# Second cross attention: the last part in three steps of four key chunks, and three PSUM banks for its maxima

## The chip, the cores and the metric

The kernel runs on all 8 cores of one Trainium2 chip. Each core takes 2 of the 16 batch items and computes both decoder layers for them; the cores exchange nothing. The time is the device time in microseconds of the slowest core, and several executions give a median.

## What is computed

Two transformer layers follow each other: self attention, cross attention to a context of 1500 rows, and a feed-forward block. The change lies in the cross attention of the second layer (16 heads of 8 dimensions, 56 query rows, 1500 key rows for each batch item):

```python
h = _layernorm(x, ln2_w, ln2_b)
q = (h @ q_w + q_b).reshape(B, T, H, HD).transpose(0, 2, 1, 3)
k = (enc @ k_w + k_b).reshape(B, S, H, HD).transpose(0, 2, 1, 3)
v = (enc @ v_w + v_b).reshape(B, S, H, HD).transpose(0, 2, 1, 3)
attn = jnp.einsum('bhtd,bhsd->bhts', q, k) * scale
attn = jnp.where(enc_mask[:, None, None, :], neg, attn)
attn = jax.nn.softmax(attn, axis=-1)
ca = jnp.einsum('bhts,bhsd->bhtd', attn, v).transpose(0, 2, 1, 3).reshape(B, T, C)
x = x + ca @ out_w + out_b
```

## The kernel before

Every engine has its own instruction stream, written out by hand, and semaphores order the engines among each other. The 1500 keys are 12 chunks of 125. The work of the second cross attention is cut into three parts (`u`): part 0 holds 12 heads of batch item 0, part 1 the same 12 heads of item 1, part 2 the last 4 heads of both items. Four row tiles of 32 partitions lie side by side in TensorE, each with 3 heads (parts 0 and 1) or 2 heads (part 2), `TILE_HEADS`. A part has 4 steps of 3 chunks, so there are 12 steps `p`: 0 to 3, 4 to 7 and 8 to 11.

A step goes through three engines:

- TensorE, `scores1_step_pe` (L1192): for each chunk four matmuls, one for each row tile, into PSUM banks 2 to 5, with 168 or 112 columns for a chunk. It waits for the exponentials of the step before, because they read the same four banks. Each of these fp32 matmuls stands in the trace as two passes, so a step of 12 matmuls has 24 rows.
- ScalarE, `exp_step_act` (L636): one ACTIVATE over all four banks into `pT`, of which there are two buffers. The last step is cut in two, two chunks (L638) and the last chunk (L639), which signals `last_p`.
- TensorE, `value_step_pe` (L674): probabilities times values, summed over all steps of a part in one bank, `VALUE_SUMS = (6, 7, 6)`. The matmuls of step p - 1 are issued after the scores of step p.

`cross1_pe` sets the order on TensorE; `cross1_act` and `cross1_dve` set it on ScalarE and VectorE. After the last step of part 0, ScalarE copies bank 6 into `o_sb` (L718, signal `ca1.o`), and after that of part 1 bank 7.

The scores of a part are shifted by a maximum for each row, which has to be known before the part begins. So while part 1 runs, TensorE also computes the 12 pieces of maxima for part 2 (L1063, `maxima1_slot_pe`; 112 x 500, two pieces in a slot, side by side in the two halves of the array). VectorE reduces each piece to one column (L1097) and signals `ca1.free`. `SLOTS_AT` puts two slots each into steps 4, 5 and 6: one between the scores and the values, one behind the values. `MAXIMA_BANKS[2] = (0, 1)`: the pieces of part 2 take banks 0 and 1 in turn, so each waits for the reduction of the piece two before it:

```python
g, banks = pieces(1, u) + i, len(MAXIMA_BANKS[u])
...
pe.wait_ge(*upto("ca1.free", max(pieces(1, u), g - banks + 1)))
```

When all are reduced, VectorE forms the negated maxima (L1131), TensorE multiplies them out (`shift1_pe`, L1138, in step 7 ahead of the values of step 6), VectorE adds them to the queries (L1170), and the scores of step 8 may start.

`pick_pe(0)` (L767, four full-size matmuls, eight rows) gathers the results of parts 0 and 1 out of `o_sb`. `PICKS_AT = 2 * STEPS + 2` places it at the end of step 10. After the last values, VectorE and ScalarE copy the sums of part 2 (L726), `pick_pe(1)` gathers them, and the projection, the layer norm and the feed-forward block end the kernel.

Of the kernel before, what the change touches and what calls it, by code (L numbers as in the profile page):

```python
# [23 lines left out]
ACT = mybir.ActivationFunctionType  # L24
# [3 lines left out]
B, S, T = 2, 56, 1500  # L28
# [8 lines left out]
KP = 125  # L37
NC = T // KP
# [32 lines left out]
PARTS = B + 1  # L71
ROW_TILES, TILE_ROWS = 4, 32
TILE_HEADS = (3, 3, 2)
PART_AT = (0, 2 * 3 * S, 4 * 3 * S, 4 * 3 * S + 4 * S)
MASK_ROW = 25
STEP_CHUNKS = 3
STEPS = NC // STEP_CHUNKS
SCORE_BANK = 2
VALUE_SUMS = (6, 7, 6)
PICKS_AT = 2 * STEPS + 2  # L80
# [23 lines left out]
def pieces(layer, u):  # L104

    return sum(maxima(layer, k) + 1 for k in range(u)) - (layer == 1 and u > 0)
# [23 lines left out]
def program(nc, a, out):  # L130
# [10 lines left out]
    def sem(name):  # L141
        name = run_of(name)[0]
        if name not in sems:
            sems[name] = ctx.enter_context(nc.semaphore(name.replace(".", "_")))
        return sems[name]

    def upto(name, value):

        shared, run = run_of(name)
        stage, _, what = shared.partition(".")  # L150
        return sem(name), value + run * FIRST.get(stage, {}).get(what, 1)

    with ctx:
# [465 lines left out]
        def exp_chunk_act(act, layer, g, scale):  # L619
# [3 lines left out]
                act.wait_ge(*upto("ca0.pv", g - DEPTH + 1))  # L623
            act.activation(pT[g % DEPTH], ps[0:KP, 2 + g % 3, 0:HS], ACT.Exp, scale=scale).then_inc(sem(n + ".p"), 1)  # L624

        def exp_step_act(act, p):

            u = p // STEPS
            cols_ = STEP_CHUNKS * TILE_HEADS[u] * S
            act.wait_ge(*upto("ca1.s", p + 1))  # L630
            if p >= 2:
                act.wait_ge(*upto("ca1.pv", p - 1))
            to = pT_step[p % 2][:, 0:ROW_TILES * cols_].rearrange("p (k r x) -> p r k x", k=STEP_CHUNKS, r=ROW_TILES)
            src = ps[0:KP, SCORE_BANK:SCORE_BANK + ROW_TILES, 0:cols_].rearrange("p r (k x) -> p r k x", k=STEP_CHUNKS)
            if p < PARTS * STEPS - 1:
                act.activation(to, src, ACT.Exp, scale=scale1).then_inc(sem("ca1.p"), 1)  # L636
                return
            act.activation(to[:, :, 0:2], src[:, :, 0:2], ACT.Exp, scale=scale1).then_inc(sem("ca1.p"), 1)  # L638
            act.activation(to[:, :, 2], src[:, :, 2], ACT.Exp, scale=scale1).then_inc(sem("last_p"), 1)  # L639

        def high_act(act, g):
            act.wait_ge(*upto("ca0.p", g + 1))
# [33 lines left out]

        def value_step_pe(pe, n):

            u, first = n // STEPS, n % STEPS * STEP_CHUNKS
            chunks, bank = range(first, first + STEP_CHUNKS), VALUE_SUMS[u]  # L680
            pe.wait_ge(*upto("ca1.p", n + 1))
            if u < B:
                pe.wait_ge(*upto("vals.done", NB * u + chunks[-1] // PB + 1))
            if n == 0:
                pe.wait_ge(*upto("vals.ones", 2))
            if n == 2 * STEPS:
                pe.wait_ge(*upto("ca1.o", 1))

            def probs_of(c, pair):
                at = ((c - first) * (6, 6, 4)[u] + pair) * QT  # L690
                return pT_step[n % 2][:, at:at + QT]

            for c in chunks:
                if u == B and c == NC - 1:
                    pe.wait_ge(*upto("last_p", 1))
                for t in range(4):
                    if u < B:
                        mm = value_pe(pe, bank, t, 0, u, c, t, probs_of(c, t), c == 0, False)
                    else:
                        mm = value_pe(pe, bank, t, 0, t // 2, c, 6 + t % 2, probs_of(c, t), c == 0, c == NC - 1)  # L700
            if n == STEPS - 2:
                shift1_pe(pe, 1)
            if u < B:
                for c in chunks:
                    for i in range(2):
                        mm = value_pe(pe, bank, 2 * (c % 2) + i, QT, u, c, 4 + i, probs_of(c, 4 + i), False, c >= NC - 2)
            mm.then_inc(sem("ca1.pv"), 1)
# [5 lines left out]
                     ps[0:ONE + 1, 6 + u % 2, 0:HS].rearrange("p (h s) -> p h s", s=S)).then_inc(sem("ca0.o"), 1)  # L713

        def output1_act(act, u):
            act.wait_ge(*upto("ca1.pv", STEPS * (u + 1)))
            if u < B:
                act.copy(o_sb[:, 0:4, u, 0:S], ps[:, VALUE_SUMS[u], 0:2 * QT].rearrange("p (h s) -> p h s", s=S)  # L718
                         ).then_inc(sem("ca1.o"), 1)
                return  # L720
            last_output(act, act.copy, 0, "ca1.o")

        def last_output(eng, copy, b, signal):
            eng.wait_ge(*upto("ca1.pv", PARTS * STEPS))
            eng.wait_ge(*upto("o_zero", 1))
            copy(o_sb[half(b), 4:6, b, 0:S], ps[half(b), VALUE_SUMS[B], 0:QT].rearrange("p (h s) -> p h s", s=S)  # L726
                 ).then_inc(sem(signal), 1)
# [140 lines left out]

        def cross1_pe(pe):

            for p in range(PARTS * STEPS):
                u, s = p // STEPS, p % STEPS
                scores1_step_pe(pe, p)
                if p == 0:
                    keep_clock_pe(pe, VALUE_SUMS[0], PAIR_CLOCK)
                maxima1_slot_pe(pe, slots_at(p)[0])
                if p == 0:
                    keep_clock_pe(pe, VALUE_SUMS[0], PAIR_CLOCK)
                if p == 2 * STEPS - 1:
                    shift1_pe(pe, 2)  # L880
                if p >= 1:
                    value_step_pe(pe, p - 1)
                maxima1_slot_pe(pe, slots_at(p)[1])
                if p == PICKS_AT:
                    pick_pe(pe, 0)
            value_step_pe(pe, PARTS * STEPS - 1)
            keep_clock_pe(pe, 3, 2)
            pick_pe(pe, 1)
            project_cross1_pe(pe)
# [23 lines left out]
            headsT_out(act.copy, act, 3, 1)  # L913

        def cross1_act(act):
            for p in range(PARTS * STEPS):
                exp_step_act(act, p)
                if p > 0 and p % STEPS == 0:
                    output1_act(act, p // STEPS - 1)
            output1_act(act, PARTS - 1)  # L920
# [18 lines left out]

        def cross1_dve(dve):  # L940
            maxima1_slot_dve(dve, 0)
            for p in range(PARTS * STEPS):
                u, s = p // STEPS, p % STEPS
                for slot in slots_at(p):
                    maxima1_slot_dve(dve, slot)
                if s == STEPS - 1 and u + 1 < PARTS:
                    shift1_dve(dve, u + 1)
            picked_dve(dve, 0)
            last_output(dve, dve.tensor_copy, 1, "last_o")
            picked_dve(dve, 1)  # L950
            headsT1_dve(dve)
# [113 lines left out]

        SLOTS_AT = ((1, 2), (3, 4), (5, 6), (None, None), (7, 8), (9, 10), (11, 12))
        SLOT_PIECES = ((), (3, 3, 2, 3, 2, 3, 2), (2,) * 6)
        MAXIMA_BANKS = ((), (0, 1, 7), (0, 1))

        def slots_at(p):  # L1070
            return SLOTS_AT[p] if p < len(SLOTS_AT) else (None, None)
# [1 line left out]
        def of_slot(slot):  # L1073

            u, k = (1, slot) if slot < len(SLOT_PIECES[1]) else (2, slot - len(SLOT_PIECES[1]))
            for i in range(sum(SLOT_PIECES[u][:k]), sum(SLOT_PIECES[u][:k + 1])):
                yield u, i, MAXIMA_BANKS[u][i % len(MAXIMA_BANKS[u])]

        def maxima1_slot_pe(pe, slot):

            if slot is None:
                return
            for u, i, bank in of_slot(slot):
                g, banks = pieces(1, u) + i, len(MAXIMA_BANKS[u])
                if i == 0:
                    pe.wait_ge(*upto("ca1.qr", u + 2))
                    pe.wait_ge(*upto("keys.r", NB * (u + 1)))
                pe.wait_ge(*upto("ca1.free", max(pieces(1, u), g - banks + 1)))
                maximum1_pe(pe, u, i, bank)

        def maxima1_slot_dve(dve, slot):
# [83 lines left out]

        def scores1_step_pe(pe, p):

            u, c = p // STEPS, p % STEPS * STEP_CHUNKS
            width = TILE_HEADS[u] * S
            if c == 0:  # L1180
                pe.wait_ge(*upto("keys.f", NB * (u + 1)))
                if u > 0:
                    pe.wait_ge(*upto("ca1.free", pieces(1, u + 1)))
            if p == 0:
                pe.wait_ge(*upto("first_shift.q", 2))
                pe.wait_ge(*upto("vals.done", 2 * NB))
            else:
                pe.wait_ge(*upto("ca1.p", p))
            for k in range(STEP_CHUNKS):
                keys = slice((c + k) * KP, (c + k + 1) * KP)  # L1190
                for r in range(ROW_TILES):
                    mm = pe.matmul(ps[0:KP, SCORE_BANK + r, k * width:(k + 1) * width], k_t[row_tile(r), u, keys],  # L1192
                                   part(q_full, u)[row_tile(r), r % 2 * width:(r % 2 + 1) * width],
                                   start=True, stop=True)
            mm.then_inc(sem("ca1.s"), 1)
# [610 lines left out]
```

## Time and profile before

| What | Value |
|---|---|
| median of 3 runs | 204.17 us (204.13 to 204.76) |
| the profiled execution: its own time | 204.47 us |
| the profiled execution: span of its slowest core (core 6) | 202.7 us |
| spans of the 8 cores in it | 200.7 to 202.7 us |
| TensorE busy | 185.9 us (92%) |
| VectorE, ScalarE busy | 113.8 us, 113.4 us (56% each) |
| granted TensorE clock, all cores | 1.000 |

The profile shows one execution on its slowest core, in microseconds from the start of its span. "PE" is TensorE's matmuls, "PEld" its weight loads, which run beside earlier matmuls; "DVE" is VectorE, "ACT" ScalarE. In a timeline row the first number is the start, the second how long the engine was busy in the group, and a bracket at the end gives the idle time ahead of it and what ended that. A line number is one of the kernel before, unless it is said to be one of the changed kernel.

### The profile page before, as it was taken

What the parts mean: (1) busy time and instruction counts of PE and PEld (TensorE: products, weight loads), DVE (VectorE), ACT (ScalarE), POOL (GpSimd) and SP (SyncE); (2) the same over time, 40 slices, a digit from 0 to 9 for tenths busy, and PEclk for the clock granted to TensorE, in tenths of its full rate; (3) what the DMA queues carried; (4) which work ended last, traced back from release to release, by engine and by line L of the source; (5) the groups of instructions that cost most, each with busy time, mean ns of one, the idle gap of its engine ahead of it and who ended that gap; (6) DMA issues with size and microseconds to landing.
All of it is one profiled execution on the core that took longest, in us unless ns stands there. A gap on an engine that the chain in (4) does not pass through costs nothing.

```text
span 202.7 us, 4100 instructions; the slowest of 8 cores (200.7 to 202.7 us)
## 1 busy us (share of the span) xinstructions
PE 185.9 (92%) x1690; PEld 151.9 (75%) x1690; DVE 113.8 (56%) x217; ACT 113.4 (56%) x190; POOL 60.2 (30%) x78
## 2 busy tenths in 40 slices
PE   0598979999999999999999999999999999998994
PEld 0585968768888878988887799688667677776793
DVE  4138866977865747573223235644897894760131
ACT  2026556668777777578798366442312547465522
POOL 6801047895314422422257154121400000000010
PEclk9999999999999999999999999999999999999999
DMA  5999990000000000000000000000000000000000
GB/s 86 292 316 323 229 301 21 6 0 0 2 0 3 0 0 0 3 0 0 0 0 5 0 0 0 3 0 0 3 2 0 3 3 0 3 3 3 3 0 13
DMA packets 3458, 8.25 MB, mean 41 GB/s; under 512 B 784, under 2 KB 1296, under 8 KB 3440
## 3 DMA queue, kind: packets, MB, share of 16 engines
q1 hardware_dynamic: 3296, 7.93, 13.8%
q8 instruction: 13, 0.21, 0.4%
q10 hardware_dynamic: 144, 0.07, 0.1%
q14 instruction: 5, 0.04, 0.1%
HBM read 7.92 MB, written 0.07 MB: 39 GB/s over the span
## 4 chain that ended last, share of the span: by engine, by line
PE 79%; DVE 10%; ACT 4%; DMA 3%; issue 2%; POOL 1%; SPq 0%; DVEq 0%; POOLq 0%
PE ps L1192 6%; PE ps L1063 5%; PE ps L609 5%; PE ps L616 5%; PE ps L667 5%; PE ps L610 5%; PE ps L669 5%; PE ps L668 4%; PE ps L674 4%; PE ps L528 3%; DMA sa_wq<-in_sa_wq 3%; PE ps L351 3%; PE ps L1263 3%; DVE pmax L548 3%; PE ps L1264 2%; PE ps L295 2%
## 5 line engine op out<-in xcount | busy, mean ns | idle before, releaser
L647 POOL TENSOR_TENSOR p_lo<-pT,p_hi 125x448 fp32r<-125x448 f32 x20 | 23.8, 1192 | 40.9 <-ACT p_hi L643 40.9
L624 ACT ACTIVATE pT<-ps 125x448 f32<-125x448 f32 x48 | 26.1, 544 | 13.6 <-PE ps L616 12.6
L636 ACT ACTIVATE pT<-ps 125x2016 f32<-125x2016 f32 (+1 forms) x11 | 18.7, 1699 | 17.5 <-PE ps L1192 17.5
L643 ACT CAST p_hi<-pT 125x448 fp32r<-125x448 f32 x48 | 27.2, 568 | 1.4
L555 DVE TENSOR_REDUCE pmax<-ps 128x1 f32<-128x500 f32 x30 | 19.9, 676 | 11.7 <-PE ps L528 11.6
L647 DVE TENSOR_TENSOR p_lo<-pT,p_hi 125x448 fp32r<-125x448 f32 x28 | 18.5, 659 | 12.3 <-ACT p_hi L643 11.9
L322 POOL TENSOR_TENSOR rstd<-var,neg_half 128x1 f32<-128x1 f32 x6 | 3.3, 557 | 73.8 <-DVE var L304 73.8
L1097 DVE TENSOR_REDUCE pmax<-ps 112x1 f32<-112x500 f32 x30 | 18.5, 672 | 4.7 <-PE ps L1063 4.6
L609 PE MATMUL ps<-q_lo,c_hi 96*125 96x448 f32 x48 | 18.2, 380 | 0.0
L667 PE MATMUL ps<-p_hi,cv_hi 125*97 125x448 f32 x48 | 17.8, 370 | 0.1
L616 PE MATMUL ps<-q_hi,c_hi 97*125 97x448 f32 x48 | 17.7, 369 | 0.0
L610 PE MATMUL ps<-q_hi,c_lo 96*125 96x448 f32 x48 | 17.6, 366 | 0.0
L669 PE MATMUL ps<-p_lo,cv_hi 125*97 125x448 f32 x48 | 17.5, 366 | 0.0
L668 PE MATMUL ps<-p_hi,cv_lo 125*97 125x448 f32 x48 | 17.5, 365 | 0.0
L1192 PE MATMUL ps<-q_bd,k_t 32*125 32x168 f32 (+1 forms) x288 | 12.8, 306 | 1.1 <-ACT pT L636 1.0
L1063 PE MATMUL ps<-k_r,q_r 64*112 64x500 f32 x48 | 13.1, 472 | 0.1
L1192 PEld LDWEIGHTS ps<-q_bd,k_t 32*125 32x125 f32 x288 | 10.1, 182 | 3.9 <-ACT pT L636 2.7
L674 PE MATMUL ps<-pT,vals 125*32 125x112 f32 x384 | 12.7, 263 | 0.3 <-ACT pT L638 0.3
L528 PE MATMUL ps<-c_hi,q_hi 96*128 96x500 f32 x30 | 11.5, 393 | 0.1
L674 PEld LDWEIGHTS ps<-pT,vals 125*32 125x32 f32 x384 | 9.4, 110 | 2.7 <-issue 1.4
L295 PE MATMUL ps<-idle 128*128 128x128 f32 x76 | 11.2, 282 | 0.0
L295 PEld LDWEIGHTS ps<-idle 128*128 128x128 f32 x76 | 9.9, 192 | 1.0 <-issue 0.7
(192 smaller groups left out, 364.8 us busy)
## 6 DMA issues: line engine op xcount, KB each, us to landing
ctxa<-in_ctx SPq DMA_DIRECT2D x2, 594.0 KB, 10.8
full<-in_full SPq DMA_DIRECT2D x1, 535.0 KB, 13.1
sa_wq<-in_sa_wq SPq DMA_DIRECT2D x1, 512.0 KB, 6.4
sa_wk<-in_sa_wk SPq DMA_DIRECT2D x1, 512.0 KB, 7.3
sa_wv<-in_sa_wv SPq DMA_DIRECT2D x1, 512.0 KB, 8.5
sa_wo<-in_sa_wo SPq DMA_DIRECT2D x1, 512.0 KB, 10.3
ca_wq<-in_ca_wq SPq DMA_DIRECT2D x1, 512.0 KB, 12.9
ca_wo<-in_ca_wo SPq DMA_DIRECT2D x1, 512.0 KB, 16.4
```

Source lines behind the costliest of these rows:

```text
L295: pe.matmul(ps[:, bank, 0:128], idle[:, :], idle[:, :], start=True, stop=True)
L609: pe.matmul(dst, c_hi[b][0:C, keys], unit(q_lo, u, C), start=True, stop=False)
L610: pe.matmul(dst, c_lo[b][:, keys], unit(q_hi, u, C), start=False, stop=False)
L616: pe.matmul(ps[0:KP, 2 + g % 3, 0:HS], c_hi[b][0:ONE + 1, keys], unit(q_hi, u, ONE + 1), start=False, stop=True).then_inc(sem(n + ".s"), 1)
L624: act.activation(pT[g % DEPTH], ps[0:KP, 2 + g % 3, 0:HS], ACT.Exp, scale=scale).then_inc(sem(n + ".p"), 1)
L643: act.copy(p_hi[g % DEPTH][:, :], pT[g % DEPTH][:, :]).then_inc(sem("ca0.ph"), 1)
L647: eng.tensor_tensor(p_lo[g % DEPTH][:, :], pT[g % DEPTH][:, :], p_hi[g % DEPTH][:, :].bitcast(F32), ALU.subtract).then_inc(sem("ca0" + sig ...
L667: pe.matmul(dst, cv_hi[b][:, c, :], high[:, :], start=(c == 0), stop=False)
L668: pe.matmul(dst, cv_lo[b][:, c, :], high[:, :], start=False, stop=False)
L669: pe.matmul(dst, cv_hi[b][:, c, :], lows[:, :], start=False, stop=(c == NC - 1)).then_inc(sem("ca0.pv"), 1)
L674: return pe.matmul(ps[TILE_COLS * t:TILE_COLS * (t + 1), bank, at:at + QT], vals[:, b, c, pair, :], probs_, start=start, stop=stop)
L1192: mm = pe.matmul(ps[0:KP, SCORE_BANK + r, k * width:(k + 1) * width], k_t[row_tile(r), u, keys], part(q_full, u)[row_tile(r), r % 2 * widt ...
```

## The change

Part 2 gets steps of four chunks: three of them, 8 to 10, in place of four. The ACTIVATE of the last step is cut into three chunks and one. `PICKS_AT` stays 10. The 12 pieces of maxima of part 2 get a bank each from a list: the first four stay in banks 0 and 1, and from the fifth on bank 6 joins, which waits once for `ca1.o` of part 0.

```diff
+LAST_CHUNKS = 4
+TOTAL_STEPS = 2 * STEPS + NC // LAST_CHUNKS
...
+        def step(p):
+
+            u = min(p // STEPS, B)
+            chunks = STEP_CHUNKS if u < B else LAST_CHUNKS
+            return u, (p - u * STEPS) * chunks, chunks
+
         def exp_step_act(act, p):
 
-            u = p // STEPS
-            cols_ = STEP_CHUNKS * TILE_HEADS[u] * S
+            u, first, chunks = step(p)
+            cols_ = chunks * TILE_HEADS[u] * S
...
-            if p < PARTS * STEPS - 1:
+            if p < TOTAL_STEPS - 1:
                 act.activation(to, src, ACT.Exp, scale=scale1).then_inc(sem("ca1.p"), 1)
                 return
-            act.activation(to[:, :, 0:2], src[:, :, 0:2], ACT.Exp, scale=scale1).then_inc(sem("ca1.p"), 1)
-            act.activation(to[:, :, 2], src[:, :, 2], ACT.Exp, scale=scale1).then_inc(sem("last_p"), 1)
+            act.activation(to[:, :, 0:chunks - 1], src[:, :, 0:chunks - 1], ACT.Exp, scale=scale1).then_inc(sem("ca1.p"), 1)
+            act.activation(to[:, :, chunks - 1], src[:, :, chunks - 1], ACT.Exp, scale=scale1).then_inc(sem("last_p"), 1)
...
-            u, first = n // STEPS, n % STEPS * STEP_CHUNKS
-            chunks, bank = range(first, first + STEP_CHUNKS), VALUE_SUMS[u]
+            u, first, count = step(n)
+            chunks, bank = range(first, first + count), VALUE_SUMS[u]
...
-            for p in range(PARTS * STEPS):
-                u, s = p // STEPS, p % STEPS
+            for p in range(TOTAL_STEPS):
                 scores1_step_pe(pe, p)
...
-        MAXIMA_BANKS = ((), (0, 1, 7), (0, 1))
+        MAXIMA_BANKS = ((), (0, 1, 7) * 6, (0, 1, 0, 1, 6, 0, 1, 6, 0, 1, 6, 0))
...
-                yield u, i, MAXIMA_BANKS[u][i % len(MAXIMA_BANKS[u])]
+                yield u, i, MAXIMA_BANKS[u][i]
...
-                g, banks = pieces(1, u) + i, len(MAXIMA_BANKS[u])
+                earlier = [k for k in range(i) if MAXIMA_BANKS[u][k] == bank]
...
-                pe.wait_ge(*upto("ca1.free", max(pieces(1, u), g - banks + 1)))
+                if bank == 6 and not earlier:
+                    pe.wait_ge(*upto("ca1.o", 1))
+                pe.wait_ge(*upto("ca1.free", pieces(1, u) + (earlier[-1] + 1 if earlier else 0)))
                 maximum1_pe(pe, u, i, bank)
...
-            u, c = p // STEPS, p % STEPS * STEP_CHUNKS
+            u, c, chunks = step(p)
...
-            for k in range(STEP_CHUNKS):
+            for k in range(chunks):
```

The other lines of the diff replace the count of steps, `PARTS * STEPS`, by `TOTAL_STEPS`.

On TensorE the end of part 2 stands as follows before, from the scores of step 10 on (L1192 scores, L674 values, L767 the pick; a row with a bracket waits for the semaphores that it names):

```order
L1192 MATMUL ps<-q_bd,k_t 125x112 [waits ca_p]
L1192 MATMUL ps<-q_bd,k_t 125x112 x11
L674 MATMUL ps<-pT1,vals 32x112 [waits ca_p]
L674 MATMUL ps<-pT1,vals 32x112 x11
L767 MATMUL ps<-full,o_sb 128x36 [waits ca_o]
...
L1192 MATMUL ps<-q_bd,k_t 125x112 [waits ca_p]
L1192 MATMUL ps<-q_bd,k_t 125x112 x11
L674 MATMUL ps<-pT0,vals 32x112 [waits ca_p]
L674 MATMUL ps<-pT0,vals 32x112 x11
L674 MATMUL ps<-pT1,vals 32x112 [waits ca_p]
```

and in the changed kernel (its own line numbers: L1201 scores, L682 values, L775 the pick), again from the scores of step 10 on:

```order
L1201 MATMUL ps<-q_bd,k_t 125x112 [waits ca_p]
L1201 MATMUL ps<-q_bd,k_t 125x112 x15
L682 MATMUL ps<-pT,vals 32x112 [waits ca_p]
L682 MATMUL ps<-pT,vals 32x112 x15
L775 MATMUL ps<-full,o_sb 128x36 [waits ca_o]
...
L682 MATMUL ps<-pT,vals 32x112 [waits ca_p]
L682 MATMUL ps<-pT,vals 32x112 x11
L682 MATMUL ps<-pT,vals 32x112 [waits last_p]
```

Step 10 is now the last one, so the pick, which before stood ahead of the last scores, stands between the values of the last step but one and those of the last.

On TensorE in step 5 of the changed kernel, the first slot of maxima behind the scores reads:

```order
L1201 MATMUL ps<-q_bd,k_t 125x168 [waits ca_p]
L1201 MATMUL ps<-q_bd,k_t 125x168 x11
L1070 MATMUL ps<-k_r,q_r 112x500 [waits ca_free,ca_o]
L1070 MATMUL ps<-k_r,q_r 112x500 [waits ca_free]
L682 MATMUL ps<-pT,vals 32x112 [waits vals_done,ca_p]
L682 MATMUL ps<-pT,vals 32x112 x17
L1070 MATMUL ps<-k_r,q_r 112x500 [waits ca_free] x2
```

The wait for `ca_o` at its first piece is new; no instruction of this stretch has changed its place. On ScalarE and VectorE the order is the one of before, with one step fewer.

## Rows read from the trace of the kernel before

**Rows 1.** The page: busy time by engine, granted clock, share of the chain by engine, one load group (busy us, mean ns).

```profile
PE 185.9 (92%) x1690; PEld 151.9 (75%) x1690; DVE 113.8 (56%) x217; ACT 113.4 (56%) x190; POOL 60.2 (30%) x78
...
PEclk9999999999999999999999999999999999999999
...
PE 79%; DVE 10%; ACT 4%; DMA 3%; issue 2%; POOL 1%; SPq 0%; DVEq 0%; POOLq 0%
...
L1192 PEld LDWEIGHTS ps<-q_bd,k_t 32*125 32x125 f32 x288 | 10.1, 182 | 3.9 <-ACT pT L636 2.7 <-issue 1.2
```

**Rows 2.** Busy time in step 9: length, five engines, clock, DMA share, GB/s.

```profile
184.49:186.82 2.33, 1.64 (x48) 1.28 (x48) 0.00 (x0) 1.48 (x2) 0.00 (x0) 1.00 0.03 7
```

**Rows 3.** Timeline of TensorE's weight loads, steps 5 and 6.

```profile
172.36 0.88 PEld L1192 LDWEIGHTS ps<-q_bd,k_t 32*125 32x125 f32 x24 [0.23 <-ACT pT L636]
173.43 0.21 PEld L1063 LDWEIGHTS ps<-k_r,q_r 64*112 64x112 f32 x2 [0.19 <-DVE pmax L1097]
173.87 0.91 PEld L674 LDWEIGHTS ps<-pT,vals 125*32 125x32 f32 x36 [0.23 <-issue]
174.95 0.48 PEld L1063 LDWEIGHTS ps<-k_r,q_r 64*112 64x112 f32 x2 [0.17 <-issue]
175.66 0.88 PEld L1192 LDWEIGHTS ps<-q_bd,k_t 32*125 32x125 f32 x24 [0.24 <-ACT pT L636]
...
178.28 0.45 PEld L1063 LDWEIGHTS ps<-k_r,q_r 64*112 64x112 f32 x2 [0.17 <-issue]
```

**Rows 4.** Timeline of ScalarE, the copy of part 0 and step 5.

```profile
172.00 0.34 ACT L718 COPY o_sb<-ps 128x224 f32<-128x224 f32 x1
173.56 1.85 ACT L636 ACTIVATE pT<-ps 125x2016 f32<-125x2016 f32 x1 [1.23 <-PE ps L1192]
```

**Rows 5.** Timeline of VectorE, steps 5 to 7.

```profile
173.94 1.26 DVE L1097 TENSOR_REDUCE pmax<-ps 112x1 f32<-112x500 f32 x2 [0.53 <-PE ps L1063]
...
178.79 1.26 DVE L1097 TENSOR_REDUCE pmax<-ps 112x1 f32<-112x500 f32 x2 [0.29 <-PE ps L1063]
180.09 0.25 DVE L1131 TENSOR_REDUCE n<-pmax 112x4 f32<-112x16 f32 x2
```

**Rows 6.** Timeline of TensorE's weight loads, steps 7 to 11.

```profile
181.02 0.91 PEld L674 LDWEIGHTS ps<-pT,vals 125*32 125x32 f32 x36
182.14 0.78 PEld L1192 LDWEIGHTS ps<-q_bd,k_t 32*125 32x125 f32 x24 [0.21 <-issue]
...
184.49 0.74 PEld L1192 LDWEIGHTS ps<-q_bd,k_t 32*125 32x125 f32 x24 [0.55 <-ACT pT L636]
...
186.82 0.74 PEld L1192 LDWEIGHTS ps<-q_bd,k_t 32*125 32x125 f32 x24 [0.94 <-ACT pT L636]
187.67 0.54 PEld L674 LDWEIGHTS ps<-pT,vals 125*32 125x32 f32 x24
188.39 0.97 PEld L767 LDWEIGHTS ps<-full,o_sb 128*128 128x128 f32 x8 [0.17 <-issue]
189.38 0.74 PEld L1192 LDWEIGHTS ps<-q_bd,k_t 32*125 32x125 f32 x24
...
191.34 0.59 PEld L674 LDWEIGHTS ps<-pT,vals 125*32 125x32 f32 x24 [0.56 <-ACT pT L638]
```

**Rows 7.** Timeline of ScalarE, the exponentials of steps 8 to 11.

```profile
183.15 1.29 ACT L636 ACTIVATE pT<-ps 125x1344 f32<-125x1344 f32 x1 [1.12 <-PE ps L1192]
...
185.48 1.29 ACT L636 ACTIVATE pT<-ps 125x1344 f32<-125x1344 f32 x1 [0.81 <-PE ps L1192]
187.81 1.29 ACT L636 ACTIVATE pT<-ps 125x1344 f32<-125x1344 f32 x1 [1.04 <-PE ps L1192]
190.37 0.92 ACT L638 ACTIVATE pT<-ps 125x896 f32<-125x896 f32 x1 [1.27 <-PE ps L1192]
191.19 0.54 ACT L639 ACTIVATE pT<-ps 125x448 f32<-125x448 f32 x1
```

**Rows 8.** Timeline of all engines, the copy behind the last values.

```profile
192.25 0.28 DVE L726 COPY o_sb<-ps 64x112 f32<-64x112 f32 x1 [2.23 <-PE ps L674]
```

More of the change, by code:

```diff
@@ L632, in exp_step_act @@
                 act.wait_ge(*upto("ca1.pv", p - 1))
-            to = pT_step[p % 2][:, 0:ROW_TILES * cols_].rearrange("p (k r x) -> p r k x", k=STEP_CHUNKS, r=ROW_TILES)
-            src = ps[0:KP, SCORE_BANK:SCORE_BANK + ROW_TILES, 0:cols_].rearrange("p r (k x) -> p r k x", k=STEP_CHUNKS)
-            if p < PARTS * STEPS - 1:
+            to = pT_step[p % 2][:, 0:ROW_TILES * cols_].rearrange("p (k r x) -> p r k x", k=chunks, r=ROW_TILES)
+            src = ps[0:KP, SCORE_BANK:SCORE_BANK + ROW_TILES, 0:cols_].rearrange("p r (k x) -> p r k x", k=chunks)
+            if p < TOTAL_STEPS - 1:
                 act.activation(to, src, ACT.Exp, scale=scale1).then_inc(sem("ca1.p"), 1)
                 return
-            act.activation(to[:, :, 0:2], src[:, :, 0:2], ACT.Exp, scale=scale1).then_inc(sem("ca1.p"), 1)
-            act.activation(to[:, :, 2], src[:, :, 2], ACT.Exp, scale=scale1).then_inc(sem("last_p"), 1)
+            act.activation(to[:, :, 0:chunks - 1], src[:, :, 0:chunks - 1], ACT.Exp, scale=scale1).then_inc(sem("ca1.p"), 1)
+            act.activation(to[:, :, chunks - 1], src[:, :, chunks - 1], ACT.Exp, scale=scale1).then_inc(sem("last_p"), 1)
         def high_act(act, g):
@@ L715, in output1_act @@
         def output1_act(act, u):
-            act.wait_ge(*upto("ca1.pv", STEPS * (u + 1)))
             if u < B:
+                act.wait_ge(*upto("ca1.pv", STEPS * (u + 1)))
                 act.copy(o_sb[:, 0:4, u, 0:S], ps[:, VALUE_SUMS[u], 0:2 * QT].rearrange("p (h s) -> p h s", s=S)
@@ L723, in last_output @@
         def last_output(eng, copy, b, signal):
-            eng.wait_ge(*upto("ca1.pv", PARTS * STEPS))
+            eng.wait_ge(*upto("ca1.pv", TOTAL_STEPS))
             eng.wait_ge(*upto("o_zero", 1))
@@ L885, in cross1_pe @@
                     pick_pe(pe, 0)
-            value_step_pe(pe, PARTS * STEPS - 1)
+            value_step_pe(pe, TOTAL_STEPS - 1)
             keep_clock_pe(pe, 3, 2)
@@ L915, in cross1_act @@
         def cross1_act(act):
-            for p in range(PARTS * STEPS):
+            for p in range(TOTAL_STEPS):
                 exp_step_act(act, p)
@@ L941, in cross1_dve @@
             maxima1_slot_dve(dve, 0)
-            for p in range(PARTS * STEPS):
+            for p in range(TOTAL_STEPS):
                 u, s = p // STEPS, p % STEPS
```

## The prediction

> **What bounds the kernel now.** I read the page first. TensorE is busy for 92% of the span, 79% of the chain that ended last lies on it, and its granted clock is the full one, the 2.4 GHz level, in every slice [rows 1]. So an edit pays where it shortens what TensorE waits for, or its own work on the chain. Then I read the timelines of TensorE, ScalarE and VectorE through steps 4 to 11, since the change touches nothing else.
>
> Two stretches differ in what ends last. In part 1 a step takes 3.30 us (scores at 172.36, the next at 175.66) and TensorE's order sets it [rows 3]. The exponentials of step 5 end at 173.56 + 1.85 = 175.41 [rows 4]. In part 2 the next scores start 0.05 us after the exponentials: 183.15 + 1.29 = 184.44 [rows 7], scores at 184.49 [rows 6]. By that the scores of step 6 could start at 175.46, and they start 0.20 later. What is late is the second slot of maxima. A slot whose banks are free takes 0.44 (173.43 to 173.87), but the one at 174.95 takes 0.71 up to the next scores [rows 3]: its second piece needs bank 1, whose earlier piece is the second of two reductions that run from 173.94 for 1.26 [rows 5].
>
> In part 2 ScalarE and TensorE take turns: scores, exponentials, scores. In step 9 TensorE is busy for 1.64 of 2.33 us [rows 2]. One place is different: the pick stands at 188.39 for 0.99 us and delays the last scores to 189.38 [rows 6], where the exponentials of step 10 (187.81 + 1.29 = 189.10 [rows 7]) would have let them start at 189.15. So the pick costs 0.23 now.
>
> **Part one of the change: the banks.** The first four pieces of part 2 keep their banks, so the stall in step 4 stays. In step 5 the fifth piece takes bank 6. Its new wait is for the copy of part 0, which ends at 172.34 [rows 4], while TensorE comes to the piece at 173.43 [rows 3]: 1.09 us to spare, so nothing queued behind it waits. In the second slots of steps 5 and 6 every bank has by then been reduced at least one reduction ago, so a slot takes 0.44 in place of 0.71. Step 5: TensorE would be ready at 174.95 + 0.44 = 175.39, the exponentials allow 175.46, so step 6 starts 0.20 earlier. Step 6 gains another 0.20, and step 7 starts 0.40 earlier.
>
> The second 0.20 doesn't reach part 2. The chain to step 8 starts at the last two pieces (loads at 178.28 [rows 3], 2.62 us behind the scores of step 6), goes through their reductions (178.79, 1.26), the negation (180.09) [rows 5], the shift products and the values of step 6 (181.02) to the scores at 182.14 [rows 6]. VectorE takes the two reductions one after the other, so a stalled second piece never delayed them. This chain moves with the start of step 6 alone: **-0.20 us** at the start of step 8. Bounds: nothing, if the chain is tied to something else, and -0.40, if all of it came through.
>
> **Part two: three steps of four chunks.** Prices of a fourth chunk:
>
> - Scores: the loads of a step take 0.74 for six groups of four, of which one load takes 0.18 [rows 1] (so groups are (0.74 - 0.18) / 5 = 0.11 apart). Two groups more are +0.22. In proportion it would be 0.85 / 3 = 0.28, from 186.82 to 187.67 [rows 6]. I take 0.22, since the 0.18 is paid once for a step; 0.28 is the high bound. From scores to exponentials it is now 184.49 to 185.48, 0.99 [rows 6, 7], so 1.21.
> - Exponentials: 1.29 us for 1344 columns [rows 7] and 1.85 for 2016 [rows 4] make 0.83 ns for a column; 1792 columns take 1.29 + 448 x 0.83 ns = 1.66. The high bound is a separate instruction for the fourth chunk, 1.29 + 0.54 = 1.83 [rows 7].
> - Values: a step takes 0.72 (187.67 to 188.39 [rows 6]). Its six groups of loads take 0.54, so 0.09 each; two more are +0.18, and I take 0.90. In proportion it would be 0.96.
>
> A cycle of part 2 is then 1.21 + 1.66 + 0.05 = 2.92 for four chunks, against 2.33 for three. Call the start of step 8 zero. Its scores take 0.02 longer than the others do (182.14 to 183.15), so step 9 starts at 2.94 and step 10, the last, at 5.86. There TensorE issues scores (0.85 + 0.22 = 1.07), the values of step 9 (0.90) and then the pick (0.99), and only then the last values: 5.86 + 2.96 = 8.82. Before, the last values started at 191.34 and the copy of their sums followed 0.91 later [rows 6, 8]; with 0.18 for two more groups it starts at 8.82 + 1.09 = 9.91. In the kernel before it is 192.25 - 182.14 = 10.11. So part 2 gives **-0.20 us**.
>
> What it could have given: the first three chunks of step 10 are through the exponentials at 5.86 + 1.21 + 1.29 + 0.05 = 8.41, and the pick holds the last values for another 0.41. The step saved is worth about 0.6; the pick, which is no longer ahead of scores but ahead of the last values, takes 0.41 of it. The split last chunk is ready by 8.41 + 0.54 = 8.95 [rows 7] and is needed only behind six groups of values, at 8.82 + 0.54 = 9.36, so it holds nothing. VectorE's two short operations behind the pick run while TensorE does the last values. Buffers: two are enough, since the values of step 8 end long before the exponentials of step 10. All that follows the copy is untouched, and so is ScalarE's copy of part 1 behind step 8.
>
> TensorE's longest pause in part 2 is now behind the values of step 8: 2.92 - 1.07 - 0.90 = 0.95 us. The same length stands in the trace ahead of step 10 (0.94 [rows 6]), with the clock granted in full [rows 1], so I price the clock at nothing. The Trainium skill, TensorE: Matmul & The Clock Gate, section "A second HAM failure mode: psum-queue depth-cycling", says that short pauses between groups of matmuls, as banks are taken in turn, can make the clock swing between its two levels; by it the sum would be that of rival D. The trace of before, with the same pause, shows no swing.
>
> **The sum.** -0.20 - 0.20 = -0.40 us. The profiled execution took 204.47 (span 202.7 and 1.8 around it), which would become 204.1; it lies 0.30 above the median of 204.17, from which the same step gives **203.8**. Unknown sizes: the banks between 0 and -0.40; scores +0.06 in three places (0.18), exponentials +0.17 in two (0.34), values +0.06 in two (0.12). The ends are -0.60 and +0.44, so 203.6 to 204.6.
>
> **The rivals.**
> - B, the pick finds room. If its matmuls slip in beside the values around them, the last values start at 8.41: -0.20 - 0.61 = -0.81, 203.4. For it: the weight loads run ahead of the matmuls. Against it: the slot of 0.99 in the trace is already measured between loads, and TensorE's order puts the pick ahead of the last values.
> - C, the banks give nothing, because the start of step 8 hangs on VectorE alone, or because the next wait of step 5 or 6 takes over: -0.20, 204.0. For it: the chain to step 8 leads through VectorE for 1.5 us. Against it: VectorE sits idle ahead of each pair of reductions, waiting for TensorE [rows 5].
> - D, the slower side: the clock falls to 1.2 GHz in the pause of step 9. From there the scores, values, pick and last values (1.07 + 0.90 + 0.99 + 0.90 = 3.9 us) would take twice as long: about +3.5 in all, 207.7. It decides where a pause is longer than any that the full clock has survived here; mine comes out as long as the longest. Against it: TensorE's busy share of a cycle, (1.07 + 0.90) / 2.92 = 67%, is near the 70% of step 9 now [rows 2].
>
> **How the numbers follow.** A measurement of this kernel can tell about 0.3%, 0.6 us, from no change. My forecast has a chance of 0.70, B 0.12, C 0.14, D 0.04. The forecast and C lie within 0.6 us of before. B lies outside, and so does a lower end of the forecast when the runs scatter as those of before do (204.13 to 204.76): together 0.20 for faster. D and the high end of the unknown sizes give 0.06 for slower, and 0.74 is left for the same. The range takes in B and the high bounds but for their last tenth: 203.3 to 204.5.
>
> **What would show it.** In the profile after: second slots of steps 5 and 6 without the 0.48 us of split loads, scores to scores 3.1 us there; about 0.2 us less from step 4 to step 8; cycles of part 2 near 2.9 us; the exponentials of a full step near 1.66; the pick at work while the last three chunks' exponentials are already done, and some 0.4 us between their end and the last values. I would be wrong in kind if the last values began right at the end of those exponentials (B), if step 8 came no earlier (C), or if a clock below full stood in the last slices (D).

## The result and the profile after

The changed kernel takes 203.63 us (median of 16 runs, 203.08 to 204.72), the kernel before 204.34 us in the 16 runs beside it. The ratio is 0.9965, with a 95% interval from 0.9952 to 0.9978: 0.45 to 0.98 us less. Forecast were 203.8 us and a step of -0.40 from the median shown ahead.

The time of the slowest core scatters by more than the change is worth, and the scatter lies ahead of the stretch that was changed: in the two profiled executions the cores reach the first scores of this cross attention between 152.7 and 155.2 us. So I read the change with a ruler inside the trace, from the first scores of step 0 to VectorE's copy of part 2's sums (before L1192 and L726). On the 8 cores of an execution it agrees within 0.05 us. The table gives medians over the 8 cores of one execution each.

| Kernel | step 5 | step 6 | step 7 | step 8 | last values' copy (ruler) |
|---|---|---|---|---|---|
| before | 17.20 | 20.50 | 23.80 | 26.97 | 37.07 |
| after | 17.19 | 20.29 | 23.40 | 26.68 | 36.55 |

The ruler falls by 0.52 us, inside the interval that the runs give. Up to step 8 it is 0.29, from there to the copy 0.23 (9.87 in place of 10.10). What lies behind the copy has the same median in both, to 0.02 us (10.39 and 10.37).

The timeline of TensorE's weight loads in the changed kernel (L1070 maxima, L1147 shift products, L1201 scores, L682 values, L775 the pick), on its slowest core:

```profile
171.36 0.17 PEld L1070 LDWEIGHTS ps<-k_r,q_r 64*112 64x112 f32 x1 [0.17 <-issue]
171.69 0.17 PEld L1070 LDWEIGHTS ps<-k_r,q_r 64*112 64x112 f32 x1 [0.16 <-DVE pmax L1106]
172.09 0.88 PEld L1201 LDWEIGHTS ps<-q_bd,k_t 32*125 32x125 f32 x24 [0.23 <-ACT pT L644]
173.16 0.17 PEld L1070 LDWEIGHTS ps<-k_r,q_r 64*112 64x112 f32 x2 [0.19 <-issue]
173.56 0.91 PEld L682 LDWEIGHTS ps<-pT,vals 125*32 125x32 f32 x36 [0.23 <-issue]
174.64 0.17 PEld L1070 LDWEIGHTS ps<-k_r,q_r 64*112 64x112 f32 x2 [0.17 <-issue]
175.20 0.88 PEld L1201 LDWEIGHTS ps<-q_bd,k_t 32*125 32x125 f32 x24 [0.38 <-ACT pT L644]
176.26 0.17 PEld L1070 LDWEIGHTS ps<-k_r,q_r 64*112 64x112 f32 x2 [0.19 <-issue]
176.67 0.92 PEld L682 LDWEIGHTS ps<-pT,vals 125*32 125x32 f32 x36 [0.23 <-issue]
177.76 0.17 PEld L1070 LDWEIGHTS ps<-k_r,q_r 64*112 64x112 f32 x2 [0.17 <-issue]
178.30 0.88 PEld L1201 LDWEIGHTS ps<-q_bd,k_t 32*125 32x125 f32 x24 [0.37 <-ACT pT L644]
179.88 0.52 PEld L1147 LDWEIGHTS ps<-ident,n 112*128 112x128 f32 x4 [0.71 <-DVE n L1140]
180.51 0.91 PEld L682 LDWEIGHTS ps<-pT,vals 125*32 125x32 f32 x36
181.59 0.96 PEld L1201 LDWEIGHTS ps<-q_bd,k_t 32*125 32x125 f32 x32 [0.17 <-issue]
...
184.52 0.96 PEld L1201 LDWEIGHTS ps<-q_bd,k_t 32*125 32x125 f32 x32 [0.93 <-ACT pT L644]
185.59 0.73 PEld L682 LDWEIGHTS ps<-pT,vals 125*32 125x32 f32 x32
187.44 0.96 PEld L1201 LDWEIGHTS ps<-q_bd,k_t 32*125 32x125 f32 x32 [1.12 <-ACT pT L644]
188.51 0.73 PEld L682 LDWEIGHTS ps<-pT,vals 125*32 125x32 f32 x32
189.42 0.97 PEld L775 LDWEIGHTS ps<-full,o_sb 128*128 128x128 f32 x8 [0.17 <-issue]
190.41 0.73 PEld L682 LDWEIGHTS ps<-pT,vals 125*32 125x32 f32 x32
```

The pair at 171.36 in step 4 is still split in two by a wait for VectorE; those at 174.64 and 177.76 stand as one row of 0.17, where the row of before at 174.95 took 0.48 [rows 3]. The first slot of step 6 (176.26) takes 0.41 up to the values; in the kernel before it took 0.45, with a short wait for VectorE:

```profile
176.73 0.22 PEld L1063 LDWEIGHTS ps<-k_r,q_r 64*112 64x112 f32 x2 [0.19 <-DVE pmax L1097]
177.18 0.93 PEld L674 LDWEIGHTS ps<-pT,vals 125*32 125x32 f32 x36 [0.23 <-issue]
```

Scores now wait for the exponentials in steps 6 and 7 (0.38 and 0.37 us), at a distance of 3.11 and 3.10. At the end the pick (189.42 to 190.41) stands right ahead of the last values.

ScalarE's timeline in the same execution:

```profile
173.29 1.85 ACT L644 ACTIVATE pT<-ps 125x2016 f32<-125x2016 f32 x1 [1.22 <-PE ps L1201]
...
179.50 1.85 ACT L644 ACTIVATE pT<-ps 125x2016 f32<-125x2016 f32 x1 [1.25 <-PE ps L1201]
182.80 1.66 ACT L644 ACTIVATE pT<-ps 125x1792 f32<-125x1792 f32 x1 [1.45 <-PE ps L1201]
...
185.73 1.66 ACT L644 ACTIVATE pT<-ps 125x1792 f32<-125x1792 f32 x1 [1.02 <-PE ps L1201]
188.65 1.29 ACT L646 ACTIVATE pT<-ps 125x1344 f32<-125x1344 f32 x1 [1.26 <-PE ps L1201]
```

Four chunks take 1.66 us. The first three of step 10 end at 188.65 + 1.29 = 189.94, so their values could start at 189.99; they start at 190.41, 0.42 later, behind the pick.

VectorE's timeline, the last reductions of maxima, the negation, and the copy that ends the ruler:

```profile
175.16 1.26 DVE L1106 TENSOR_REDUCE pmax<-ps 112x1 f32<-112x500 f32 x2 [0.23 <-PE ps L1070]
...
178.28 1.26 DVE L1106 TENSOR_REDUCE pmax<-ps 112x1 f32<-112x500 f32 x2 [0.25 <-PE ps L1070]
179.58 0.25 DVE L1140 TENSOR_REDUCE n<-pmax 112x4 f32<-112x16 f32 x2
...
191.46 0.28 DVE L734 COPY o_sb<-ps 64x112 f32<-64x112 f32 x1 [0.41 <-PE ps L682]
```

Step 7's scores start at 178.30, their issue takes about 1.07, and TensorE then idles until the negation at 179.58 is done: the shift products come at 179.88. In the list of the cores' spans and granted clocks the row of this execution's slowest core reads:

```profile
core 4: 201.8 us, clock 1.000
```

### The profile page after: what moved, and what is told of

The parts are those of the page before. It is cut to its first block, busy times and chain, and to the rows that moved or that the text cites. A ratio compares the mean times of both kernels' runs of the same rounds, so it can differ in the third digit from the quotient of the medians.

```text
span 201.8 us, 4099 instructions; the slowest of 8 cores (199.6 to 201.8 us)
## 1 busy us (share of the span) xinstructions
PE 185.2 (92%) x1690; PEld 151.6 (75%) x1690; DVE 113.8 (56%) x217; ACT 113.3 (56%) x189; POOL 60.2 (30%) x78
## 4 chain that ended last, share of the span: by engine, by line
PE 79%; DVE 10%; ACT 4%; DMA 3%; issue 2%; POOL 1%; SPq 0%; DVEq 0%; POOLq 0%
PE ps L1201 5%; PE ps L1070 5%; PE ps L611 5%; PE ps L618 5%; PE ps L675 5%; PE ps L677 5%; PE ps L612 5%; PE ps L676 5%; PE ps L682 4%; PE ps L530 3%; PE ps L353 3%; PE ps L1272 3%; DVE pmax L550 3%; DMA sa_wq<-in_sa_wq 3%; ACT pT L644 3%; PE ps L1273 2%
## 5 line engine op out<-in xcount | busy, mean ns | idle before, releaser
L644 ACT ACTIVATE pT<-ps 125x2016 f32<-125x2016 f32 (+1 forms) x10 | 18.1, 1814 | 16.6 <-PE ps L1201 16.6
L1201 PE MATMUL ps<-q_bd,k_t 32*125 32x168 f32 (+1 forms) x288 | 12.5, 305 | 1.8 <-ACT pT L644 1.6
L1201 PEld LDWEIGHTS ps<-q_bd,k_t 32*125 32x125 f32 x288 | 9.9, 182 | 4.6 <-ACT pT L644 3.5
L1070 PE MATMUL ps<-k_r,q_r 64*112 64x500 f32 x48 | 12.4, 471 | 0.1
L682 PE MATMUL ps<-pT,vals 125*32 125x112 f32 x384 | 12.4, 262 | 0.0
L682 PEld LDWEIGHTS ps<-pT,vals 125*32 125x32 f32 x384 | 9.5, 109 | 1.9 <-issue 1.4
```

Of the source, the lines that this page charges most:

```text
L682: return pe.matmul(ps[TILE_COLS * t:TILE_COLS * (t + 1), bank, at:at + QT], vals[:, b, c, pair, :], probs_, start=start, stop=stop)
```

## The experiments

My theory had two separate terms, the banks (steps 5 to 8) and the four-chunk steps (step 8 to the copy), and two places where a gain is lost: the chain through VectorE ahead of step 8, and the pick ahead of the last values. All but the last of the six runs were also timed several times beside the kernel before; the last has one execution. The ruler tells more, since each term is a few tenths of a microsecond. Diffs are against the changed kernel.

| Kernel | step 5 | step 6 | step 7 | step 8 | ruler | ratio to before (95%) |
|---|---|---|---|---|---|---|
| old banks, four chunks | 17.19 | 20.50 | 23.80 | 26.97 | 36.85 | 1.0011 (0.9993 to 1.0029) |
| three banks, three chunks | 17.20 | 20.30 | 23.41 | 26.70 | 36.79 | 0.9989 (0.9968 to 1.0011) |
| pick in step 9 | 17.20 | 20.31 | 23.41 | 26.71 | 36.20 | 0.9965 (0.9947 to 0.9983) |
| pick in step 9, bank 7 | 16.99 | 20.10 | 23.20 | 26.49 | 35.98 | 0.9945 (0.9925 to 0.9965) |
| the same, a piece moved ahead | 16.99 | 20.10 | 23.30 | 26.47 | 35.98 | 0.9953 (0.9938 to 0.9967) |
| after, last two reductions halved | 17.19 | 20.30 | 23.40 | 26.57 | 36.46 | one execution, 203.52 us |

### The four-chunk steps alone

```diff
-        MAXIMA_BANKS = ((), (0, 1, 7) * 6, (0, 1, 0, 1, 6, 0, 1, 6, 0, 1, 6, 0))
+        MAXIMA_BANKS = ((), (0, 1, 7) * 6, (0, 1) * 6)
```

> The changed kernel with the maxima of part 2 in banks 0 and 1 in turn, as before: four-chunk steps alone. Theory (banks and steps are two separate gains): the start of step 8 is back at 26.97 us behind step 0 (26.69 with three banks), steps 5 to 6 and 6 to 7 take 3.30 again, and from step 8 to the copy it stays at 9.87, so the ruler is 36.83. Rival (the four-chunk steps help steps 5 to 7 too, or the banks help part 2 too): step 8 stays near 26.69, or the stretch behind it changes.

Step 8 is back at 26.97, steps 5 to 7 are 3.30 apart again, and from step 8 to the copy it takes 9.88. The theory holds: the four-chunk steps do nothing ahead of step 8. In time their 0.22 us can't be told from no change: the ratio's interval has 1 inside.

### The banks alone

```diff
-LAST_CHUNKS = 4
+LAST_CHUNKS = 3
```

> The changed kernel with three-chunk steps in part 2, so that only the three banks are left of the change. Theory: step 8 starts 26.69 us behind step 0, 0.28 earlier than before, and from step 8 to the copy it takes 10.10 as before, with the pick ahead of the last scores, so the ruler is 36.79. Rival (the wait for the copy of part 0, or the chain through VectorE, eats the gain where part 2 does not hide it): step 8 at 26.97 and the ruler at 37.07.

Step 8 at 26.70 and 10.09 from there on: the banks give 0.27 to 0.28 by themselves, and the wait for the copy of part 0 takes nothing of it. The two gains add up: 0.28 and 0.22 make 0.50, of 0.52 with both. In time the banks alone can't be told from no change either.

### The pick one step earlier

```diff
-PICKS_AT = 2 * STEPS + 2
+PICKS_AT = 2 * STEPS + 1
```

> The changed kernel with the pick of parts 0 and 1 one step earlier, behind the values of step 8 in step 9. Ruler: from the first scores of step 0 to VectorE's copy of part 2's sums, 37.07 us before and 36.55 after the change (median of 8 cores). Theory (the pick stands on TensorE ahead of the last values while their exponentials are done): step 9 has 1.07 of scores, 0.91 of values and 0.99 of pick, 2.97 against a cycle of 2.92, so step 10 starts 0.05 later, the last values start 0.05 behind the first exponentials of step 10, and the ruler falls by 0.37 to 36.18. The time falls by as much, about 0.2% below the changed kernel. Rival (the last values hang on something else that ends at the same time: the exponentials of the last chunk, or VectorE's two operations behind the pick): the ruler stays at 36.55 or rises by 0.05 to 36.60.

The ruler is 36.20. TensorE's weight loads around the pick, from step 9 on:

```profile
184.96 0.96 PEld L1201 LDWEIGHTS ps<-q_bd,k_t 32*125 32x125 f32 x32 [0.93 <-ACT pT L644]
186.03 0.73 PEld L682 LDWEIGHTS ps<-pT,vals 125*32 125x32 f32 x32
186.94 0.97 PEld L775 LDWEIGHTS ps<-full,o_sb 128*128 128x128 f32 x8 [0.17 <-issue]
187.93 0.96 PEld L1201 LDWEIGHTS ps<-q_bd,k_t 32*125 32x125 f32 x32
189.00 0.73 PEld L682 LDWEIGHTS ps<-pT,vals 125*32 125x32 f32 x32
190.48 0.73 PEld L682 LDWEIGHTS ps<-pT,vals 125*32 125x32 f32 x32 [0.75 <-ACT pT L646]
```

and ScalarE's last full piece:

```profile
189.14 1.29 ACT L646 ACTIVATE pT<-ps 125x1344 f32<-125x1344 f32 x1 [1.31 <-PE ps L1201]
```

The pick fills the pause of step 9 and makes that step 2.97 in place of 2.92. The last values now start 0.05 us behind the exponentials (190.43, 190.48). So the 0.42 was the pick, and 0.35 of it comes back. The last chunk's exponentials and VectorE's two operations held nothing. The expected 0.2% of time below the changed kernel isn't seen: the ratio to the kernel before is 0.9965, as for the change itself, and each interval is wider than that step.

### A free bank for the fourth piece

With the pick in step 9 as well:

```diff
-        MAXIMA_BANKS = ((), (0, 1, 7) * 6, (0, 1, 0, 1, 6, 0, 1, 6, 0, 1, 6, 0))
+        MAXIMA_BANKS = ((), (0, 1, 7) * 6, (0, 1, 0, 7, 6, 1, 0, 6, 1, 0, 6, 1))
...
+            if n == STEPS:
+                pe.wait_ge(*upto("ca1.free", pieces(1, 2) + 4))
             if n == 2 * STEPS:
                 pe.wait_ge(*upto("ca1.o", 1))
```

> The pick in step 9 as in the run with that alone, and the fourth piece of maxima in bank 7, which is free until the first values of part 1 in step 5 (these now wait for that piece's reduction). Theory (the stall in the second slot of step 4 is of the same kind as those that the change removed): step 4 to step 5 falls from 3.33 to about 3.13, every later step starts 0.20 earlier, and the ruler is 35.98; its wait is over 0.2 us ahead of the values that it guards and costs nothing. Rival (step 4 hangs on the exponentials, or the new wait holds the values of step 4): step 5 starts no earlier, or its values do not, and the ruler stays at 36.18.

Step 5 starts at 16.99, 0.21 earlier, and everything behind it moves along. The second slot of step 4 is one row now:

```profile
171.41 0.17 PEld L1072 LDWEIGHTS ps<-k_r,q_r 64*112 64x112 f32 x2 [0.17 <-issue]
171.93 0.88 PEld L1203 LDWEIGHTS ps<-q_bd,k_t 32*125 32x125 f32 x24 [0.34 <-ACT pT L644]
```

The ruler is 35.98, 1.09 below the kernel before; the runs give 203.07 us against 204.18, 0.35% to 0.75% less. No other version here has a shorter ruler. The interval of its ratio overlaps that of the change itself, so it is the ruler, 36.55 against 35.98, that puts it ahead.

### The last piece but one ahead of the values

```diff
-        SLOT_PIECES = ((), (3, 3, 2, 3, 2, 3, 2), (2,) * 6)
+        SLOT_PIECES = ((), (3, 3, 2, 3, 2, 3, 2), (2, 2, 2, 2, 3, 1))
```

> The run with bank 7 and the pick in step 9, and in step 6 three pieces of maxima ahead of the values and one behind them, in place of two and two. Theory (the start of step 8 hangs on the last reductions of step 6, which is why only one of the two 0.20 gains came through): VectorE can reduce three of the last four pieces during the values, so the last reduction ends some 0.24 earlier and step 8 starts when the exponentials of step 7 end: 26.30 us behind step 0 in place of 26.49, and the ruler (first scores of step 0 to the copy of part 2's sums) is 35.79 in place of 35.98. Rival (step 8 hangs on TensorE's own work of step 7, shift products and values, and not on VectorE): step 8 stays at 26.49 and the ruler at 35.98.

Step 8 is 0.02 earlier and the ruler the same. These are the rival's numbers, but the rows tell another story. TensorE's weight loads in steps 6 and 7:

```profile
175.96 0.40 PEld L1072 LDWEIGHTS ps<-k_r,q_r 64*112 64x112 f32 x3 [0.19 <-issue]
176.60 0.93 PEld L682 LDWEIGHTS ps<-pT,vals 125*32 125x32 f32 x36 [0.25 <-issue]
177.69 0.17 PEld L1072 LDWEIGHTS ps<-k_r,q_r 64*112 64x112 f32 x1 [0.17 <-issue]
178.10 0.88 PEld L1203 LDWEIGHTS ps<-q_bd,k_t 32*125 32x125 f32 x24 [0.23 <-ACT pT L644]
179.25 0.52 PEld L1149 LDWEIGHTS ps<-ident,n 112*128 112x128 f32 x4 [0.27 <-DVE n L1142]
179.88 0.91 PEld L682 LDWEIGHTS ps<-pT,vals 125*32 125x32 f32 x36
181.26 0.99 PEld L1203 LDWEIGHTS ps<-q_bd,k_t 32*125 32x125 f32 x32 [0.48 <-issue]
```

A slot of three takes 0.64 us and the lone piece 0.41, as long as a pair. The broken pair makes step 6 longer by 0.10 (step 7 at 23.30 in place of 23.20), which eats what VectorE's earlier end allowed. From step 7 to step 8 it is 3.17 now, in place of 3.29, and TensorE's loads stand idle for 0.48 ahead of step 8's scores. So TensorE's own work doesn't set step 8 in this run, and the rival's numbers came for another reason. But two things moved at once, and how much VectorE's chain holds can't be read from it cleanly; the next run was made to leave the pairs alone.

### The last two reductions halved

The last two pieces of maxima are reduced over 250 of their 500 columns; the other half is left out of the maximum.

```diff
+                width = BLK // 2 if u == 2 and i >= 10 else BLK
-                dve.tensor_reduce(pmax[0:QT, u % B, t, k:k + 1], ps[0:QT, bank, 0:BLK], AX.X, ALU.max
+                dve.tensor_reduce(pmax[0:QT, u % B, t, k:k + 1], ps[0:QT, bank, 0:width], AX.X, ALU.max
```

> The changed kernel with the last two reductions of part 2's maxima over 250 of their 500 columns (half of these two pieces is left out of the maximum); no instruction changes its place and no piece its pair. Theory (of the 0.40 that step 7 gained, 0.20 is lost because step 8 waits for the chain of last reductions, negation, shift products and values): the two reductions take some 0.4 us less together, the shift products start when TensorE comes to them, and step 8 starts behind the exponentials of step 7: 26.49 us behind step 0 in place of 26.69, so the ruler (first scores of step 0 to the copy of part 2's sums) is 36.35 in place of 36.55. Rival (TensorE's own work of step 7 sets step 8): both stay where they are. Step 7 starts at 23.40 under both.

TensorE's weight loads in step 7:

```profile
178.31 0.88 PEld L1202 LDWEIGHTS ps<-q_bd,k_t 32*125 32x125 f32 x24 [0.37 <-ACT pT L644]
179.38 0.52 PEld L1148 LDWEIGHTS ps<-ident,n 112*128 112x128 f32 x4 [0.19 <-DVE n L1141]
180.01 0.91 PEld L682 LDWEIGHTS ps<-pT,vals 125*32 125x32 f32 x36
181.48 0.99 PEld L1202 LDWEIGHTS ps<-q_bd,k_t 32*125 32x125 f32 x32 [0.56 <-issue]
```

and ScalarE's exponentials of that step:

```profile
179.52 1.85 ACT L644 ACTIVATE pT<-ps 125x2016 f32<-125x2016 f32 x1 [1.25 <-PE ps L1202]
```

The shift products follow the scores almost at once (179.38, against 179.88 in the change), and step 8 starts at 26.57, 0.11 earlier. So the chain through VectorE did take what was lost of the second gain, as the theory has it, but that was 0.11 and not 0.20.

What releases step 8 now? Its row names no semaphore ("issue"), so I go by distances. Step 7's exponentials end at 181.37, and the scores come 0.11 behind them, after TensorE's loads stood idle for 0.56. In the changed kernel they come 0.24 behind (179.50 + 1.85 = 181.35, scores at 181.59), after a pause of 0.17, as TensorE's order brings them. In the kernel before, step 7's exponentials are this row:

```profile
180.17 1.85 ACT L636 ACTIVATE pT<-ps 125x2016 f32<-125x2016 f32 x1 [1.46 <-PE ps L1192]
```

They end at 182.02, and the scores of step 8 (182.14 [rows 6]) come 0.12 behind. On all 8 cores the distance is 0.11 to 0.12 before and in this run, and 0.22 to 0.24 in the change. So step 7's exponentials release step 8 in this run and, by the same distance, released it in the kernel before; in the change it is the chain through VectorE. Against before, step 8 has here moved by 0.40, all that step 7 moved by.

The first scores of part 2 start 0.11 behind the exponentials and not 0.05, and step 8 is 2.95 long in place of 2.92. The same stands in the other two runs with four chunks and this distance (old banks, a piece moved ahead). Why is open.

## Why the prediction was right

- **What bounds it.** Right for steps 5 and 6: the stalled second pieces set them, and without them the steps are 3.11 and 3.10 apart, set by scores and exponentials (3.1 forecast). Not quite right for step 8: I had it hang on the chain through VectorE, but by the distances above step 7's exponentials released it in the kernel before, and that chain was ready only 0.02 to 0.05 earlier.
- **The banks: -0.20 forecast, -0.28 alone and -0.29 with the rest.** The mechanism was right, that step 6's gain comes through and the chain through VectorE holds back part of step 7's; the size was too small, and this term holds two thirds of the difference. Steps 6 and 7 came earlier by the 0.20 and the 0.40 that were forecast. Two small sums were missed on the way to step 8. First, 0.05: the slot at 173.43, which I took for one with free banks and priced at 0.44, had a short wait of its own; its row shows loads of 0.21 and VectorE as the releaser [rows 3]. So had the one in step 6, which the chain to step 8 passes: 0.45. In the changed kernel such a slot takes 0.40 or 0.41, so the last pieces come 2.56 behind step 6's scores and not 2.62, and the values of step 6 5.31 behind them and not 5.36. Second, 0.04: from the values of step 6 to step 8's scores it takes 1.08 (180.51 to 181.59) in place of 1.12 [rows 6]. By the distances above, the 0.04 was the wait for step 7's exponentials, which moved by the full 0.40 and no longer come last; over the 8 cores it is 0.02 to 0.05.
- **Four-chunk steps: -0.20 forecast, -0.22 to -0.23 measured.** The prices held: 1.66 for the exponentials, cycles of 2.93 and 2.92, 2.97 from the last scores to the last values. The copy came 1.05 behind the start of the last values, not 1.09: the last loads of before, on which I built, took 0.59 where others take 0.54 [rows 6]. They pause until about 191.78, which is 0.05 behind the last chunk's exponentials (191.19 + 0.54 = 191.73 [rows 7]); with three chunks ahead of that one the wait is gone.
- **The pick.** Right in place and size: 0.41 forecast, 0.42 in the trace, and the run with the pick in step 9 took 0.35 of it back. Rival B is out.
- **Rival C** is out: the banks alone move step 8 by 0.27 to 0.28. What it rests on, VectorE's chain, does hold step 8 in the changed kernel, but only for the last 0.11.
- **Rival D** is out. TensorE's weight loads pause for 1.12 us ahead of step 10, longer than the 0.94 of before [rows 6], which I had not forecast: my 0.95 was counted from slots, and I set it beside a pause between loads. By the condition that I had put on D it could have come. The granted clock stayed at 1.000 on all cores, the 2.4 GHz level. The Trainium skill, TensorE: Matmul & The Clock Gate, section "A second HAM failure mode: psum-queue depth-cycling", tells of a kernel in which short pauses between groups of matmuls, with banks taken in turn, made the clock swing. This trace doesn't show it: pauses of 0.93 and 1.12 us between groups came with no swing.
- **The sum.** -0.40 forecast, -0.52 on the ruler. The medians give -0.71 with the ends at -0.45 and -0.98; the ruler is in there, and the 0.19 between it and the medians isn't clear of scatter. That the changed kernel is faster the runs show. The ratio's interval (0.22% to 0.48% less) lies on both sides of the 0.3% that I had set as the bound of what can be told, so on which side of it the change lies they don't decide.

## What to carry to other kernels

When steps are merged, look at what was placed by step number: an operation that sat ahead of the last scores, at 0.23 us, came to sit ahead of the last values, at 0.42, and took most of what the saved step gave. A chain of small terms can be added up to a tenth of a microsecond if each slot is read from a row that waits for nothing; a row that names a releaser is not a free slot, however short its wait. And a wait removed in the middle of a chain is worth what the next chain lets through, so ask ahead of each merge point which of two arrivals comes last, and by how much: ahead of step 8 the two were some 0.04 us apart, and they changed places.

## What the runs showed of the hardware

Two matmuls of 64 rows, in the two halves of the array and in two banks, cost as much as one. From its loads to the next instruction's a pair of pieces of 500 columns took 0.40 or 0.41 us (in front of values, changed kernel); in the run with a piece moved ahead a single piece took 0.41 (in front of scores), three pieces 0.64.
